# A GRU's input brought in as 32-column quarters and turned by VectorE, in place of four transposes on TensorE

### Which function is being tuned?

```python
def gru(initial_state, inputs, W_ih, W_hh, b_ih, b_hh):     # inputs [64, 64, 512]
    def cell(h, x):
        gi = x @ W_ih + b_ih
        gh = h @ W_hh + b_hh
        i_r, i_z, i_n = jnp.split(gi, 3, axis=-1)
        h_r, h_z, h_n = jnp.split(gh, 3, axis=-1)
        r = jax.nn.sigmoid(i_r + h_r)
        z = jax.nn.sigmoid(i_z + h_z)
        n = jnp.tanh(i_n + r * h_n)
        h_new = (1.0 - z) * n + z * h
        return (h_new, h_new)
    ...
x = x + gru(cond_2048, x, W_ih, W_hh, b_ih, b_hh)
x = x + block(x, cond_2048, ada_w, ada_b, qkv_w, qkv_b, out_w, out_b, ffn_w1, ffn_b1, ffn_w2, ffn_b2)
```

### Which lines change?

The load of a pair is cut into 16 DMAs, each of 32 rows of one step and one 32-column quarter of each of the four 128-column blocks (pieces of 128 bytes), so that x_pair holds every 32x32 block at the place that it has in the turned tile, but not turned itself. VectorE then turns all 32x32 blocks of the pair in one operation into x_turned in SBUF, in the odd step before the pair, between ar and hn. ScalarE and VectorE read x_turned for xT_hi and xT_lo. The pair's load is issued one pair earlier than before. The first pair keeps its two loads and TensorE's transposes. The waits for the bank ps_xT are changed to fit its fewer users.

```diff
--- before.py
+++ after.py
@@ -107,7 +107,12 @@
         raw_qk = [raw[:, n * 2 * D:(n + 1) * 2 * D] for n in range(4)]
         bias_r, bias_z, bias_r_hh, bias_z_hh, bias_n, bias_hn = (
             sb(n, [P, HD]) for n in ("bias_r", "bias_z", "bias_r_hh", "bias_z_hh", "bias_n", "bias_hn"))
-        x_pair = [sb(f"x_pair{i}", [P, D]) for i in range(2)]
+        x_pair = [sb(f"x_pair{i}", [P, KC, P]) for i in range(2)]
+        x_rows = x_pair[0][:].rearrange("p k b -> p (k b)")
+        x_turned = sb("x_turned", [P, KC, P])
         xT_hi = sb("xT_hi", [P, KC, P], F32R)
         xT_lo = sb("xT_lo", [P, KC, P], F32R)
 
@@ -190,6 +195,14 @@
             return (qkv_w[:, first:first + 256].rearrange("(k p) n -> p k n", p=P),
                     *(w[:, :, cols] for w in (wq, wk)[n // 2]))
 
+        def load_pair(eng, p):
+            for a in range(4):
+                for b in range(4):
+                    rows, step = slice(a % 2 * 32, a % 2 * 32 + 32), 2 * p + a // 2
+                    src = x[rows, step, :].rearrange("r (k q) -> r k q", k=KC)[:, :, b * 32:(b + 1) * 32]
+                    eng.dma_start(x_pair[p % 2][b * 32:(b + 1) * 32, :, a * 32:(a + 1) * 32], src)\
+                        .then_inc(s_xpair[p % 2], 16)
         block = ctx.enter_context(nc.Block())
 
         @block.sync
@@ -199,10 +212,6 @@
                     parts, cols = fold(c)
                     sp.dma_start(x_res[d][parts, :], x[:, 2 * p + d, cols]).then_inc(s_xres[d], 16)
 
-            def load_pair(p):
-                for e in range(2):
-                    sp.dma_start(x_pair[p % 2][e * B:(e + 1) * B, :], x[:, 2 * p + e, :]).then_inc(s_xpair[p % 2], 16)
-
             def load_slot(j, steps):
 
                 for d in range(2):
@@ -211,7 +220,8 @@
                 for i in range(steps):
                     sp.dma_start(ln_x[i * SEQS:(i + 1) * SEQS, :], res_dram[0:SEQS, j * SLOT + i, :]).then_inc(s_ln_in, 16)
 
-            load_pair(0)
+            for e in range(2):
+                sp.dma_start(x_rows[e * B:(e + 1) * B, :], x[:, e, :]).then_inc(s_xpair[0], 16)
             for c in range(2):
                 parts, cols = fold(c)
                 sp.dma_start(h[1][parts, :], cond[:, cols]).then_inc(s_h0, 16)
@@ -220,7 +230,7 @@
                 if c >= 5:
                     sp.wait_ge((s_wraw + s_whh)[c - 5], 16)
                 if c == KC:
-                    load_pair(1)
+                    load_pair(sp, 1)
                 k = c % KC
                 to, w, s = (gru_raw, w_ih, s_wraw) if c < KC else (whh, w_hh, s_whh)
                 sp.dma_start(to[:, k], w[k * P:(k + 1) * P, :]).then_inc(s[k], 16)
@@ -231,6 +241,8 @@
             for i in range(2):
                 sp.dma_start(adab_gate[i * B:(i + 1) * B, :],
                              ada_b[(2 + 3 * i) * D:(3 + 3 * i) * D].partition_broadcast(B)).then_inc(s_adab, 16)
+            sp.wait_ge(s_xtr, 1)
+            load_pair(sp, 2)
             for s in range(T):
                 p, d = s // 2, s % 2
                 sp.wait_ge(s_xh, s + 1)
@@ -244,9 +256,9 @@
                     sp.dma_start(res_dram[:, s, cols], xh[d][parts, :]).then_inc(s_store[d], 16)
                 if p + 1 < PAIRS:
                     load_res(p + 1, d)
-                if d == 0 and p + 2 < PAIRS:
-                    sp.wait_ge(s_xtr, p + 1)
-                    load_pair(p + 2)
+                if d == 0 and p + 3 < PAIRS:
+                    sp.wait_ge(s_xtr, p + 2)
+                    load_pair(sp, p + 3)
                 if 2 <= s < 8:
                     sp.wait_ge(s_wlo, KC)
                     sp.dma_start(ada_raw[:, s - 2], ada_w[:, (s - 2) * D:(s - 1) * D].rearrange("(k p) n -> p k n", p=P))\
@@ -343,6 +355,10 @@
                 nc.scalar.copy(hT_v[:, 0], ps_hT[0]).then_inc(s_hT[0], 1)
 
             def take_xT():
+                nc.scalar.copy(xT_hi[:], x_turned[:]).then_inc(s_xT_hi, 1)
+            def take_first():
+                act.wait_ge(s_xtr, 1)
                 nc.scalar.copy(xT_hi[:], ps_xT[:].rearrange("p (k b) -> p k b", k=KC)).then_inc(s_xT_hi, 1)
 
             def take_gi(g, p):
@@ -361,8 +377,7 @@
                         .then_inc(s_bias_r_in if g == R else s_bias_in, 16)
 
             load_bias(bias_r, b_ih, R)
-            act.wait_ge(s_xtr, 1)
-            take_xT()
+            take_first()
             take_hT(0)
             for i in range(2):
                 act.wait_ge(s_hT[i], 1)
@@ -430,8 +445,15 @@
                 nc.vector.tensor_copy(hT_v[:, 1], ps_hT[1]).then_inc(s_hT[1], 1)
 
             def take_xT_lo():
-                nc.vector.tensor_tensor(xT_lo[:], ps_xT[:].rearrange("p (k b) -> p k b", k=KC),
-                                        xT_hi[:].bitcast(F32), ALU.subtract).then_inc(s_xT_lo, 1)
+                nc.vector.tensor_tensor(xT_lo[:], x_turned[:], xT_hi[:].bitcast(F32), ALU.subtract).then_inc(s_xT_lo, 1)
+            def turn_x(p):
+                dve.wait_ge(s_xpair[p % 2], 16 * (16 * (p // 2) + (2 if p % 2 == 0 else 16)))
+                wait(dve, s_xT_hi, p)
+                wait(dve, s_xT_lo, p)
+                nc.vector.transpose(x_turned[:].rearrange("p k b -> p (k b)"), x_pair[p % 2][:].rearrange("p k b -> p (k b)"))\
+                    .then_inc(s_xtr, 1)
 
             def take_ada(i):
                 nc.vector.scalar_tensor_tensor(
@@ -471,7 +493,8 @@
                     .then_inc(s_qk_lo, 1)
 
             dve.wait_ge(s_xT_hi, 1)
-            take_xT_lo()
+            nc.vector.tensor_tensor(xT_lo[:], ps_xT[:].rearrange("p (k b) -> p k b", k=KC), xT_hi[:].bitcast(F32),
+                                    ALU.subtract).then_inc(s_xT_lo, 1)
             take_hT(0)
             for k in range(KC):
                 dve.wait_ge(s_whi, k + 1)
@@ -481,6 +504,7 @@
             nc.vector.tensor_tensor(bias_r[:], bias_r[:], bias_r_hh[:], ALU.add).then_inc(s_bias, 1)
             dve.wait_ge(s_bias_in, 8 * 16)
             nc.vector.tensor_tensor(bias_z[:], bias_z[:], bias_z_hh[:], ALU.add).then_inc(s_bias, 1)
+            turn_x(1)
             for s in range(T):
                 p, d = s // 2, s % 2
                 old, new = h[1 - d], h[d]
@@ -498,6 +522,8 @@
                 dve.wait_ge(s_gate, 3 * s + 1)
                 dve.wait_ge(s_gi[R], s + 1)
                 nc.vector.tensor_tensor(ar[:], ps_gate[R][:, 0:HD], gi_r[p % 2][d][:], ALU.add).then_inc(s_ar, 1)
+                if d == 1 and p + 2 < PAIRS:
+                    turn_x(p + 2)
                 dve.wait_ge(s_gate, 3 * s + 2)
                 nc.vector.tensor_tensor(hn[:], ps_gate[N][:, 0:HD], bias_hn[:], ALU.add).then_inc(s_hn, 1)
                 dve.wait_ge(s_r, s + 1)
@@ -560,10 +586,10 @@
                 for i, to in enumerate((ps_hT0, ps_gate[Z])):
                     nc.tensor.transpose(to[:, 0:P], h[d][:, i * P:(i + 1) * P], ident[:]).then_inc(s_htr, 1)
 
-            def turn_x(p):
-                pe.wait_ge(s_xpair[p % 2], 32 * (p // 2 + 1))
+            def turn_first():
+                pe.wait_ge(s_xpair[0], 2 * 16)
                 for k in range(KC):
-                    last = nc.tensor.transpose(ps_xT[:, k * P:(k + 1) * P], x_pair[p % 2][:, k * P:(k + 1) * P], ident[:])
+                    last = nc.tensor.transpose(ps_xT[:, k * P:(k + 1) * P], x_rows[:, k * P:(k + 1) * P], ident[:])
                 last.then_inc(s_xtr, 1)
 
             def project_x(g, ks):
@@ -625,12 +651,16 @@
 
             def turn_slot(j):
                 pe.wait_ge(s_ln_xn, j + 1)
+                if j:
+                    pe.wait_ge(s_ln_scaled, j)
+                else:
+                    pe.wait_ge(s_ada, 2)
                 for k in range(KC):
                     last = nc.tensor.transpose(ps_xT[:, k * P:(k + 1) * P], ln_xn[:, k * P:(k + 1) * P], ident[:])
                 last.then_inc(s_ln_T, 1)
 
             pe.wait_ge(s_ident, 1)
-            turn_x(0)
+            turn_first()
             pe.wait_ge(s_h0, 32)
             turn_h(1)
             pe.wait_ge(s_xT_hi, 1)
@@ -644,14 +674,6 @@
             for s in range(T):
                 p, d = s // 2, s % 2
                 last = p == PAIRS - 1
-                if d == 0 and not last:
-                    pe.wait_ge(s_xT_lo, p + 1)
-                    if s in (8, 10):
-                        pe.wait_ge(s_ada, (s - 6) // 2)
-                    j = slot_at(s, SLOT + 4)
-                    if j is not None:
-                        pe.wait_ge(s_ln_scaled, j + 1)
-                    turn_x(p + 1)
                 if s == 0:
                     first_gates()
                 else:
@@ -662,11 +684,11 @@
                     pe.wait_ge(s_rows, 48)
                     nc.tensor.transpose(ps_gate[N][:, 0:88], bias_rows[:], ident[0:88, 0:88]).then_inc(s_rowsT, 1)
                 if s in (7, 9):
-                    pe.wait_ge(s_xT_lo, p + 2)
+                    if s == 9:
+                        pe.wait_ge(s_ada, 1)
                     project_cond((s - 7) // 2)
```

(1 more changed line is left out.)

### What did one profiled run look like?

How to read it: one execution, slowest core, us unless ns; L and a number is a source line. 1 busy time by engine, 2 the same in 40 slices (tenths; PEclk the granted TensorE clock), 3 DMA queues, 4 the chain that set the end, 5 groups by cost and what they waited for, 6 DMA issues and landing times.

```text
span 2975.6 us, 49893 instructions
## 1 busy us (share of the span) xinstructions
PE 2948.3 (99%) x20469; PEld 2350.9 (79%) x20469; DVE 1589.5 (53%) x2897; ACT 1022.1 (34%) x1760; POOL 490.9 (16%) x679
## 2 busy tenths in 40 slices
PE   8999999999999999999999999999999999999999
PEld 5766677668888888888888888888888888888887
DVE  3444444445566663565666536656664375565633
ACT  4343343443222343332223434222343342223432
POOL 2232333330000220220002204000121040002202
PEclk9999999999999999999999999999999999999999
DMA  4311111123111232321212324112233141122321
GB/s 162 100 42 45 44 41 44 42 67 97 33 61 61 93 103 82 109 83 51 64 61 90 96 77 142 44 53 70 69 104 98 50 140 53 43 79 79 110 71 64
DMA packets 158728, 224.42 MB, mean 75 GB/s; under 512 B 15148, under 2 KB 89924, under 8 KB 158500
## 3 DMA queue, kind: packets, MB, share of 16 engines
q1 hardware_dynamic: 157540, 220.44, 23.6%
q10 hardware_dynamic: 960, 0.79, 0.1%
HBM read 195.67 MB, written 25.43 MB: 74 GB/s over the span
## 4 chain that ended last, share of the span: by engine, by line
issue 41%; PE 29%; POOL 5%; DMA 1%; DVE 0%; SPq 0%; POOLq 0%; ACT 0%; DVEq 0%; ACTq 0%
PE ps_n_u L1434 9%; PE ps_hT_u L1434 9%; PE ps_r_u L1434 9%; POOL y L1211 1%; PE ps_z_u L1546 1%; POOL y L1185 1%; PE ps_gi_z_pv L1573 1%; POOL y L1188 1%; DMA gt<-gate_dram 1%; POOL xr L1205 1%; POOL rstd L1199 1%; DMA res_dram<-xr 0%; POOL veps L1195 0%; POOL y L1214 0%; POOL shift_by L1202 0%
## 5 line engine op out<-in xcount | busy, mean ns | idle before, releaser
L1185 POOL TENSOR_TENSOR y<-y,gt 128x512 f32<-128x512 f32 x32 | 45.0, 1407 | 1331.1 <-DVE y L1372 1330.8
L1345 DVE STREAM_TRANSPOSE pT<-soft 32x128 f32<-32x128 f32 x768 | 232.1, 302 | 10.5
L1276 ACT CAST at_hi<-ps_gi_z_pv 128x512 fp32r<-128x512 f32 x64 | 37.5, 586 | 528.1 <-PE ps_xT_pv L1573 528.1
L1434 PE MATMUL ps_hT_u<-xnT_hi,shared_hi 128*128 128x512 f32 (+1 forms) x704 | 181.2, 395 | 1.2 <-PEq L93 1.2
L1434 PE MATMUL ps_r_u<-xnT_hi,shared_hi 128*128 128x512 f32 (+1 forms) x688 | 175.3, 392 | 0.0
L1434 PE MATMUL ps_n_u<-xnT_hi,shared_hi 128*128 128x512 f32 (+1 forms) x656 | 169.3, 395 | 0.0
L1434 PEld LDWEIGHTS ps_hT_u<-xnT_hi,shared_hi 128*128 128x128 f32 x704 | 128.7, 188 | 28.0 <-issue 1.4
L1434 PEld LDWEIGHTS ps_r_u<-xnT_hi,shared_hi 128*128 128x128 f32 x688 | 127.2, 188 | 26.7
L1434 PEld LDWEIGHTS ps_n_u<-xnT_hi,shared_hi 128*128 128x128 f32 x656 | 120.5, 188 | 25.2
L581 PE MATMUL ps_r_u<-whh,hT 128*64 128x256 f32 x1024 | 124.9, 386 | 1.5 <-DMA whh<-in_L_cond_W_hh_dram 1.2
L1386 DVE TENSOR_TENSOR at_lo<-v,at_hi 128x512 fp32r<-128x512 f32 x64 | 46.2, 723 | 143.0 <-ACT at_hi L1255 143.0
(11 more groups left out here) (302 smaller groups left out, 6849.6 us busy)
## 6 DMA issues: line engine op xcount, KB each, us to landing
raw<-in_L_cond_qkv_w_dram SPq DMA_DIRECT2D x120, 512.0 KB, 3.7
raw<-in_L_cond_ffn_w_dram SPq DMA_DIRECT2D x64, 512.0 KB, 3.6
raw<-in_L_cond_out_w_dram SPq DMA_DIRECT2D x40, 512.0 KB, 3.3
xr<-res_dram SPq DMA_DIRECT2D x56, 256.0 KB, 2.7
x_pair<-in_x_dram SPq DMA_DIRECT2D x64, 128.0 KB, 2.7
x_res<-in_x_dram SPq DMA_DIRECT2D x128, 64.0 KB, 2.2
res_dram<-xh SPq DMA_DIRECT2D x128, 64.0 KB, 2.1
gt<-gate_dram SPq DMA_DIRECT2D x64, 128.0 KB, 3.1
```

What stands on the lines that cost most here:

```text
L1185: nc.gpsimd.tensor_tensor(y[:, t, :], y[:, t, :], gt[n2 % 2][:], ALU.mult).then_inc(s_gated, 1)
L1276: nc.scalar.copy(to[:, :, s, :], ps_pv[s][:].rearrange("p (x t) -> p x t", t=T)).then_inc(s_at_hi, 1)
L1345: last = nc.vector.transpose(to[b * 32:(b + 1) * 32, :, a, :], frm[a * 32:(a + 1) * 32, :, b, :])
L1434: last = nc.tensor.matmul(bank(st)[:] if to is None else to, a(ha, k), w(hw, k), start=(n == 0 and k == 0), stop=(n == 2 and k == KC - 1))
```

### What were the times without the change?

| | |
|---|---|
| median of 3 runs | 2977.91 us (2977.47 to 2978.6) |
| profiled execution | 2977.41 us, span 2975.6 us, granted clock 1.0 |
| TensorE matmuls (PE) busy | 2948.3 us, 99% of the span |
| VectorE (DVE) busy | 1589.5 us, 53% |
| ScalarE (ACT) busy | 1022.1 us, 34% |
| GpSimd (POOL) busy | 490.9 us, 16% |
| transposes of x_pair on TensorE | 128, median 272 ns |
| loads of x_pair | 64 of 128 KB, median 2.7 us from issue to landing |
| issue of a step's two stores; of its two residual loads | 1.11 us; 1.24 us |
| DMA packets | 158728, 224.42 MB |

### What happened to the run time?

Change in run time: -0.26%.

The kernel with the change takes 2969.48 us (median of 8 runs, 2969.24 to 2971.18) against 2977.62 us (8 runs, 2976.99 to 2978.6): 8.1 us less, a ratio of 0.9974 with a 95% interval of 0.9964 to 0.9983. The profiled execution took 2969.32 us, its span 2967.5 us. TensorE is still busy for 99% of the span.

The account below looks back on a forecast made before the run. The prediction took TensorE, running without a pause in the recurrence, to bound the kernel. From 2977.9 us it took 13 us for transposes removed and added 6 us at the start: 2971 us, range 2963 to 2982.

Parts of the forecast that it names:

- The transposes' cost: In the recurrence, TensorE's four transposes cost about 0.44 us a pair, all on the path; 30 x 0.44 = 13 us saved.
- The turn hidden on VectorE: Ahead of hn, VectorE's turn of four times the columns takes 0.7 to 1.2 us, mostly hidden in 1.30 us idle.
- Sixteen loads in SyncE's queue: Per pair, sixteen loads take about 10 us to issue, fitting with 4.7 us of other work into some 20 us.
- The start: Before the loop, pair 1's sixteen loads ahead of whh add 8.5 us of issue; 6 us lost, between 3 and 9.
- The sum: Whole kernel: 2977.9 - 13 + 6 = 2971 us, near the edge of 0.2%; chance of faster by over 0.2% is 0.53.

### Why the prediction came out near, and where it was wrong

The kernel became 8.1 us faster because TensorE, which sets the time of the recurrence, no longer makes four transposes for each pair of steps: that is worth 13.2 us between step 1 and step 62, and the start gives 5.15 us of it back.

**The transposes' cost: right, and the main cause of the outcome.** The prediction took the room of the four transposes in TensorE's program from two distances in the timeline (0.76 us ahead of an even step, 0.32 us ahead of an odd one), 0.44 us a pair, and counted 30 pairs, because the first stood beside a wait: 13 us. From step 1 to step 62 the recurrence went from 624.01 to 610.82 us, 13.19 us less. Put back as bare work whose result nobody reads, the transposes made the kernel 13.1 us slower (2982.58 against 2969.48 us), 12.45 us of it between step 1 and step 62. TensorE is busy for all of the 610.82 us of this stretch, so that each of its instructions there is time of the kernel. The price of one is the distance of starts, not its duration: the four together show 0.60 us.

**The turn hidden on VectorE: right in the steady part.** The estimate was 0.7 to 1.2 us from the 32-column turn's 302 ns; it took 0.70 us, in a gap of 1.30 us, and left 0.69 us. The kernel turns only 32x32 blocks there; the loads already put each block where it belongs. By the Trainium skill, "VectorE: DVE Perf Modes", section "The three transpose paths", VectorE turns 32x32 blocks independently of one another and not a whole 128x128 tile; no time measured here bears on that.

**Sixteen loads in SyncE's queue: right in the steady part.** Put at some 10 us of issue a pair, they took 8.07 us in the stretch shown, and step 1 to step 62 lasted 610.82 us with them and 610.83 us with two loads of 64 whole rows in their place. They cost nothing there.

**The start: right in size by luck, wrong in its reason.** The prediction held that the sixteen loads of pair 1 delay w_hh, for which TensorE waits, and put this at 6 us, between 3 and 9. The loss was 5.15 us, and the last part of w_hh was in fact used 2.34 us later (28.42 us and not 26.08). But with pair 1's loads moved behind w_hh, its last part was there at 24.39 us, earlier than before the change, and the time was 2969.75 us, the same; in that run the turn also had to wait 1.27 us for its own data, and TensorE began step 1 at the lower clock, so it does not settle the matter alone. With matmuls whose results nobody reads put into TensorE's waits for w_hh, the gates of step 0 ran at the full clock and were done 2.4 us earlier, and yet the new state came no earlier (39.16 against 38.77 us) and the kernel took 2971.19 us. What ended last was another chain: VectorE's wait for the last bias, which ends 2.01 us later, and behind it 4.99 us in place of 1.84 until VectorE multiplies by the r gate. The new turn of pair 1 was put behind that wait in VectorE's program; ScalarE's copy of xT_hi needs its result, and ScalarE's program is in order too, so that the copies of gi_n (1.50 us) and the table load (1.28 us), done in the wait's shadow before, came after it. The 4.99 us stood there also when each pair was loaded by two loads of whole rows.

The prediction had asked of the turn only whether it fits into its gap in the steady loop. It had not asked the same of the first turn, which stands elsewhere, and took the wait that TensorE showed for the one that set the end; VectorE's wait for the bias, 8.99 us long and ended at 27.93 us, was in the same trace.

**How the two costs of the start hang together.** With the first turn moved ahead of the wait, the kernel took 2968.67 us; with two loads of whole rows for each pair, and nothing else changed, 2968.5 us; with both 2965.19 us. From 2969.48 us, each alone brings back about 1 us or less, near the spread of the runs, and both 4.3 us. Behind the chain through ScalarE stands the one through w_hh and the clock: in the trace with the turn moved, TensorE works without a break from the last part of w_hh (28.75 us) to step 1 (39.09 us), which is still 3.21 us later than before the change. So about 3.2 of the 5.15 us would have been lost on the predicted path too, and up to 1.9 us come from the turn's place. That whole loads win 3.5 us once the turn is moved fits this, but whether by an earlier w_hh or by an earlier bias no trace shows: the only one of that kernel is of its slowest execution (2968.49 us).

**The sum.** 2977.6 - 13.2 + 5.15 = 2969.6 us, measured 2969.48. The 1.5 us by which 2971 was too high are 0.85 us of the start, 0.2 us of the steady gain, and the rest the rounding and the kernel before, which ran at 2977.62 and not 2977.91 us.

**What stays open.** How much of the lateness of the last bias (2.01 us) and of w_hh (2.34 us) is due to the small loads. In four traces with sixteen loads ahead of w_hh the bias add started at 29.94 to 30.80 us; in the four others at 27.24, 27.93, 28.60 and once 29.95 us. The last part of w_hh was used at 28.42 to 29.38 us in the four, and at 24.39 to 27.77 us in the others. What the DMA engines moved (next section but one) suggests that the small loads are the greater part, but both landings also vary by themselves, and there is one trace of each kernel only. And the steady part with the transposes put back was 0.74 us shorter than before the change, which no run explains.

### What carries over to other kernels?

On an engine without pauses a removed instruction is worth the distance between starts that it opens, times its count, and this can be read before the change is made. When work moves to another engine's program, look at every place where it goes in, the one before the loop above all: an operation behind a long wait holds back, through whoever reads its result, all that the third engine used to do during that wait. And a wait shown by the busiest engine at the start doesn't make it the one that ends last; list the long waits of all engines in that stretch and see which result the first step needs last. Where two chains end close together, taking away one brings back only the distance to the other.

### What did the runs show of the hardware?

Over the whole kernel, pieces of 128 bytes cost the DMA engines little. Here is the page's part 3 with the DMA line above it, after:

```profile
DMA packets 225194, 224.45 MB, mean 76 GB/s; under 512 B 85580, under 2 KB 160356, under 8 KB 224964
## 3 DMA queue, kind: packets, MB, share of 16 engines
q1 hardware_dynamic: 224004, 220.46, 24.5%
```

Before it was 157,540 packets at 23.6%. With (24.5% x 2967.5 - 23.6% x 2975.6) x 16 = about 400 us more over 16 engines for 66,464 more packets, each further packet costs some 6 ns of one engine (from shares rounded to a tenth of a per cent, so 6 at best within 1). One of the sixteen loads took 0.43 us to issue in the median (0.31 to 1.88) against 0.60 us for one of 64 whole rows.

At the start they cost more, for there the DMA engines are busy without a break. Here is the same stretch before and after (in the line: the stretch and its length in us, busy time of the five engines, granted clock, DMA share, GB/s):

```profile
12.00:17.00 5.00, 4.45 (x11) 3.57 (x12) 3.91 (x4) 2.95 (x2) 0.00 (x0) 1.00 1.00 301
12.00:17.00 5.00, 4.74 (x11) 3.79 (x12) 3.53 (x4) 2.94 (x2) 0.00 (x0) 1.00 1.05 191
```

As busy as before, they move 191 GB/s and not 301, in the stretch in which the small loads of pair 1 are under way; from 17 to 22 us it is 342 and not 383. In all four traces with sixteen loads ahead of w_hh it is 177 to 191 GB/s from 12 to 17 us, in the four others 297 to 385. By 22 us that is some 0.75 MB less than before, and at 340 GB/s some 2.2 us, an estimate from these rates: about what the last bias and w_hh come later.

TensorE's clock: with the change it was granted at 0.50 (1.2 GHz) from 28 to 34 us, after the gates had stood in two waits of 1.55 and 2.31 us behind one another; with matmuls put into the waits it stayed at 1.00 (2.4 GHz), and the n gate took 1.90 in place of 3.63 us. By the Trainium skill, "TensorE: Matmul & The Clock Gate", section "What's actually happening", the clock has these two levels only and follows how busy the engine has been; the rows agree.
